# Every fourth chunk of the adjacency converted on GpSimd instead of ScalarE, in a two-layer graph kernel on one core

### What is the reference?

```python
def gnn0(x, adj, w_self, w_neigh):
    s = adj.astype(x.dtype) @ x[:, 0]
    s = jnp.where(jnp.sum(adj, axis=1) > 0, s, 0)
    return relu(x @ w_self.T + s[:, None] * jnp.sum(w_neigh, axis=1)[None, :])

def gnn1(x, adj, W_self, b_self, W_nb, b_nb, W_comb, b_comb):
    mask = (adj > 0).astype(x.dtype)
    agg = mask @ x / jnp.maximum(jnp.sum(mask, axis=1, keepdims=True), 1.0)
    combined = jnp.concatenate([x @ W_self + b_self, agg @ W_nb + b_nb], axis=-1)
    return relu(combined @ W_comb + b_comb)

x = layernorm(x + gnn0(x, adj, ...))      # x: 4096 x 256 float32
x = layernorm(x + gnn1(x, adj, ...))      # adj: 4096 x 4096 int32, 0 or 1
```

### What does the change do?

Chunks with n % 4 == 2, the first of them (n = 2) left out, are converted by GpSimd with a `tensor_copy` from int32 to fp8; the others stay with ScalarE. Each engine has its own semaphore and count; whoever waited for a chunk waits for the engine that converts it. GpSimd's transfers and its two moves are kept, each between the conversions of two groups: the waits ahead of them now stand ahead of the conversions behind them too. (`pool_mask_ready` is also added to the names of the semaphores.)

```diff
...
@@ -162,6 +162,15 @@
         def uses(n):
             return [m for m in range(n + 1) if slot_of(m) == slot_of(n)]
 
+        def by_pool(n):
+
+            return n % 4 == 2 and n > 2
+
+        def converted(engine, n):
+
+            count = len([m for m in range(n + 1) if by_pool(m) == by_pool(n)])
+            engine.wait_ge(S["pool_mask_ready" if by_pool(n) else "mask_ready"], count)
+
         block = ctx.enter_context(nc.Block())
 
         @block.sync
@@ -176,7 +185,7 @@
             for n in range(1, GROUPS * CHUNKS):
                 if len(uses(n)) > 1:
 
-                    sp.wait_ge(S["mask_ready"], uses(n)[-2] + 1)
+                    converted(sp, uses(n)[-2])
                 load(n, slot_of(n))
             for n, g in enumerate(FINAL_ORDER[:-1]):
                 for h in range(2):
@@ -202,23 +211,53 @@
             pool.dma_start(biasb[:, :], bcomb[0:1, :].broadcast_to((P, D))).then_inc(S["bcomb_in"], 16)
             for e in range(3, EARLY):
                 pool.dma_start(x_in[e], xtile[e]).then_inc(x_got[e], 16)
-            for g in range(EARLY, GROUPS):
+            def convert(g, c):
+                n = g * CHUNKS + c
+                pool.wait_ge(adj_in[slot_of(n)], 16 * len(uses(n)))
+                o = (g * JT + c * CT) * IW
+                nc.gpsimd.tensor_copy(mask8[:, o:o + CT * IW], stage[slot_of(n)], saturate=False
+                                      ).then_inc(S["pool_mask_ready"], 1)
+
+            def turned_x(g):
 
                 pool.wait_ge(S["l0_ready"], 2 * g)
                 pool.dma_start(x0T[:, :], xT[g]).then_inc(S["xT_in"], 16)
 
-            pool.wait_ge(S["row0_ready"], 4)
-            pool.dma_start(x_in[5], xtile[5]).then_inc(x_got[5], 16)
-            pool.wait_ge(S["row_ready"], 4)
-            pool.dma_start(x_in[6], xtile[6]).then_inc(x_got[6], 16)
-            pool.wait_ge(S["row_ready"], 5)
-            pool.dma_start(x_in[7], xtile[7]).then_inc(x_got[7], 16)
-
-            pool.wait_ge(S["l1_taken"], TPG)
-            nc.gpsimd.tensor_copy(own_end[0], own[0]).then_inc(S["own_moved"], 1)
-            pool.wait_ge(S["row0_ready"], 6)
-            pool.wait_ge(S["tp_ready"], 4)
-            nc.gpsimd.tensor_copy(x1_end[1], x1[1]).then_inc(S["own_moved"], 1)
+            def late_x(g):
+
+                if g == 5:
+                    pool.wait_ge(S["row0_ready"], 4)
+                else:
+                    pool.wait_ge(S["row_ready"], g - 2)
+                pool.dma_start(x_in[g], xtile[g]).then_inc(x_got[g], 16)
+
+            def move_homes():
+
+                pool.wait_ge(S["l1_taken"], TPG)
+                nc.gpsimd.tensor_copy(own_end[0], own[0]).then_inc(S["own_moved"], 1)
+                pool.wait_ge(S["row0_ready"], 6)
+                pool.wait_ge(S["tp_ready"], 4)
+                nc.gpsimd.tensor_copy(x1_end[1], x1[1]).then_inc(S["own_moved"], 1)
+                pool.wait_ge(S["own_moved"], 2)
+
+            for g in range(GROUPS):
+                if g == GROUPS - 3:
+
+                    converted(pool, g * CHUNKS - 1)
+                    pool.wait_ge(S["x1_ready"], TPG)
+                if g == GROUPS - 2:
+                    pool.wait_ge(S["x1_ready"], TPG * EARLY)
+                if g == GROUPS - 1:
+                    pool.wait_ge(S["biasb_ready"], 1)
+                    pool.wait_ge(S["wparts_ready"], 4)
+                    move_homes()
+                for c in range(CHUNKS):
+                    if by_pool(g * CHUNKS + c):
+                        convert(g, c)
+                if g + EARLY < GROUPS:
+                    turned_x(g + EARLY)
+                if EARLY - 1 <= g < GROUPS - 1:
+                    late_x(g + 1)
 
         @block.scalar
         def _(act):
@@ -243,6 +282,8 @@
 
             for g in range(GROUPS):
                 if g == GROUPS - 3:
+
+                    converted(act, g * CHUNKS - 2)
                     act.wait_ge(S["x1_ready"], TPG)
                 if g == GROUPS - 2:
                     act.wait_ge(S["x1_ready"], TPG * EARLY)
@@ -252,7 +293,8 @@
                 for c in range(CHUNKS):
                     if g == GROUPS - 1 and c == CHUNKS // 2:
                         act.wait_ge(S["own_moved"], 2)
-                    convert(g, c)
+                    if not by_pool(g * CHUNKS + c):
+                        convert(g, c)
                     if g >= 1:
                         split, first, last = SPLIT_BEHIND[g - 1]
                         if c == split:
@@ -639,7 +681,7 @@
                     pe.wait_ge(S["comb_taken"], g)
                 for j in range(first, end):
                     if j % CT == 0:
-                        pe.wait_ge(S["mask_ready"], g * CHUNKS + j // CT + 1)
+                        converted(pe, g * CHUNKS + j // CT)
                     q = j % 4 * SREP
                     last = mm(Sb[q:q + SREP, :], xs[:, j * SREP:(j + 1) * SREP],
                               mask8[:, (g * JT + j) * IW:(g * JT + j + 1) * IW],
```

More of the change, by code:

```diff
@@ L148, in build @@
             turned xT_taken l0_ready l0_taken wprod_ready wprod_taken wmax_ready wsum_ready wscale_steps
-            wscale_ready wparts_ready bcs_ready bias_steps biasb_ready mask_ready s_ready srow_ready comb_ready
+            wscale_ready wparts_ready bcs_ready bias_steps biasb_ready mask_ready pool_mask_ready s_ready srow_ready comb_ready
             comb_taken scol_ready dmax_ready rdeg_ready nb_scale_ready pre_ready u_ready st_ready mv_ready
```

### What did one profiled run look like?

How to read it: one execution, slowest core, us unless ns; L and a number is a source line. 1 busy time by engine, 2 the same in 40 slices (tenths; PEclk the granted TensorE clock), 3 DMA queues, 4 the chain that set the end, 5 groups by cost and what they waited for, 6 DMA issues and landing times.

```text
span 370.0 us, 6940 instructions
## 1 busy us (share of the span) xinstructions
PE 345.1 (93%) x2822; PEld 273.8 (74%) x2822; DVE 200.3 (54%) x732; ACT 164.9 (45%) x205; POOL 12.0 (3%) x24
## 2 busy tenths in 40 slices
PE   2979949969999999999999999999999999999993
PEld 1747724846867886886887688768896888888882
DVE  3335794665754734634551572157204999660875
ACT  2348838959549536658565645310011223310200
POOL 7000000000000000000000110000000000000000
PEclk9999987999999999999999999999999999999998
DMA  8999997999969906997998397000000021201010
GB/s 279 392 406 409 410 409 260 387 410 385 407 256 347 413 27 203 355 342 291 345 318 310 112 347 281 3 2 2 2 0 2 16 100 58 113 2 58 24 64 28
DMA packets 23455, 79.31 MB, mean 214 GB/s; under 512 B 2704, under 2 KB 3360, under 8 KB 23424
## 3 DMA queue, kind: packets, MB, share of 16 engines
q1 hardware_dynamic: 21456, 72.16, 52.0%
q0 software_dynamic: 1968, 6.71, 4.9%
HBM read 74.67 MB, written 4.19 MB: 213 GB/s over the span
## 4 chain that ended last, share of the span: by engine, by line
PE 86%; DVE 6%; DMA 5%; SPq 1%; issue 1%; ACT 0%
PE work L662 38%; PE acc L662 12%; PE L L709 9%; PE L L662 6%; DMA arena<-adjT_dram 5%; PE S L644 4%; PE L L598 4%; PE T L709 3%; PE T L662 2%; PE S L662 2%; PE S L655 2%; PE L L694 1%; SPq L170 1%; PE acc L612 1%; PE T L694 1%; DVE yhl L355 1%
## 5 line engine op out<-in xcount | busy, mean ns | idle before, releaser
L662 PE MATMUL work<-yhl,mask 128*128 128x256 f16 x1312 | 147.0, 273 | 0.0
L662 PEld LDWEIGHTS work<-yhl,mask 128*128 128x128 fp8e4 x1312 | 128.4, 98 | 16.6
L229 ACT ACTIVATE mask<-arena 128x1024 fp8e4<-128x1024 int32 x95 | 98.0, 1054 | 40.2 <-DMA arena<-adjT_dram 40.1
L662 PE MATMUL acc<-yhl,mask 128*128 128x256 f16 x384 | 44.6, 273 | 0.0
L662 PEld LDWEIGHTS acc<-yhl,mask 128*128 128x128 fp8e4 x384 | 37.0, 98 | 7.4 <-issue 3.0
L229 ACT ACTIVATE mask<-mask 128x1024 fp8e4<-128x1024 int32 x33 | 33.8, 1052 | 7.1 <-DMA mask<-adjT_dram 7.1
L235 ACT CAST x1T_hi<-T 128x512 f16<-128x512 f32 x8 | 4.7, 586 | 64.0 <-PE T L694 64.0
L394 DVE TENSOR_TENSOR x1T_lo<-T,x1T_hi 128x512 f16<-128x512 f32 x8 | 5.5, 690 | 49.5 <-ACT x1T_hi L235 49.5
L598 PE MATMUL L<-w,x0T 128*128 128x256 f32 x128 | 31.6, 397 | 0.2 <-DMA w<-w0T_dram 0.2
L270 ACT ACTIVATE mask<-mask,shift,rstd 128x256 f32<-128x256 f32 x20 | 10.4, 590 | 39.0 <-DVE shift L550 39.0
L598 PEld LDWEIGHTS L<-w,x0T 128*128 128x128 f32 x128 | 24.4, 198 | 4.2 <-DMA w<-w0T_dram 0.6
(11 more groups left out here) (130 smaller groups left out, 338.0 us busy)
## 6 DMA issues: line engine op xcount, KB each, us to landing
arena<-adjT_dram SPq DMA_DIRECT2D x95, 512.0 KB, 6.0
mask<-adjT_dram SPq DMA_DIRECT2D x33, 512.0 KB, 7.8
mask<-xtile_dram POOLq DMA_DIRECT2D x7, 512.0 KB, 8.2
out_dram<-mask SPq DMA_DIRECT2D x10, 256.0 KB, 2.1
x0T<-xT_dram POOLq DMA_DIRECT2D x3, 512.0 KB, 7.4
mask<-xtile_dram SPq DMA_DIRECT2D x1, 512.0 KB, 4.5
mask<-wc_dram POOLq DMA_DIRECT2D x1, 512.0 KB, 12.5
out_dram<-spare SPq DMA_DIRECT2D x2, 256.0 KB, 2.0
```

The lines of the kernel that those rows point to most:

```text
L229: nc.scalar.activation(mask8[:, o:o + CT * IW], stage[slot_of(n)], ACT.Sign, saturate=False).then_inc(S["mask_ready"], 1)
L662: last = mm(dst, mask8[:, o:o + P], yhl[:, (2 * j + part) * D:(2 * j + part + 1) * D], start=(clear and part == 0), stop=(stop and part == ...
```

### What were the times without the change?

| | before |
|---|---|
| time, median of 3 | 375.1 us (375.08 to 375.21) |
| profiled execution, its time / its span | 371.8 us / 370.0 us |
| TensorE busy | 345.1 us (93%) |
| VectorE busy | 200.3 us (54%) |
| ScalarE busy | 164.9 us (45%) |
| GpSimd busy | 12.0 us (3%) |
| TensorE busy in 0-18, 18-40, 40-75, 75-110 us | 10.8, 19.5, 29.0, 32.0 us |
| TensorE busy in 110-330 us | all of it |
| TensorE's granted clock in 40-75 us, and over the span | 0.90, 0.986 |
| transfers | 79.31 MB, mean 214 GB/s, 404 GB/s in 18-40 us |

### What was expected?

TensorE was taken to bound the kernel, with the adjacency stream second and nothing removed from the path. Sum: 375.1 + 0.3 (last group) + 0.5 (contention with VectorE) = 375.9 us, range 374.5 to 378.6.

### Did it help?

The edit cost 1.2% of the run time.

| | before | after |
|---|---|---|
| time, median of 7 runs each | 375.08 us | 378.55 us (377.13 to 380.24) |
| ratio | | 1.0123, 95% interval 1.0083 to 1.0162 |
| profiled execution, time / span | 371.8 / 370.0 us | 378.74 / 376.4 us |
| TensorE, VectorE, ScalarE, GpSimd busy | 345.1, 200.3, 164.9, 12.0 us | 350.3, 207.1, 135.6, 45.6 us |
| TensorE's granted clock, span / 75-110 us | 0.986 / 1.00 | 0.976 / 0.90 |

Slower by 1.2%. The ratio, 1.23% of 375.08 us, comes to 4.6 us; the medians lie 3.5 us apart. The profiled execution of before lies at the low end of its runs (371.8 us), so the two spans are 6.4 us apart, more than either figure.

A forecast was written before the change was run, and what follows sets the result against it.

The forecast's parts named there:

- The price of a conversion on GpSimd: For the 31 moved conversions: GpSimd's price taken from its float copy of the same size, 1.05 us.
- The order behind GpSimd's transfers: First gate: chunk 18 ready at 50.4 us, chunk 25 by about 55.3, just under the cast at 55.6.
- The last group: Last group's stream ends at 235 to 238 us, against a cast with 0.7 us to spare; 0.3 us counted.
- The contention with VectorE: GpSimd reads buffers while VectorE adds two at 48.7 us; one conversion in its way costs up to 1.05, 0.5 counted.
- The way to the other side: First three groups: ScalarE hands over x1T_hi and y sooner, 0.4 us each, ending at 373.9 us; chance of faster 0.14.

### Why was the prediction wrong: a delay of VectorE was counted at half a microsecond, and the clock behind it at nothing?

**The main cause.** GpSimd's conversions held up small instructions of VectorE at a place where TensorE waits for VectorE, and TensorE's clock fell behind the longer wait. In groups 1 and 2 the scaling of the inverse degrees (nb_scale, 4 numbers a partition), 0.21 us before, took 1.42 us and ended with the second of two conversions on GpSimd. VectorE makes x1 behind it, and in group 1 TensorE has nothing else to do: it waited 2.9 us for x1 in place of 1.7, and then ran at half its clock for some microseconds. In group 2 the same hold-up came with a step 0.9 to 1.3 us longer in the profiles, at full clock. The kernel before with only four conversions added on GpSimd at these two places, whose output nobody used, ran 0.79% slower (0.46 to 1.13), 3.0 us; with 1.22 us of VectorE's own work put there in their stead and GpSimd left alone it ran 0.97% slower (0.66 to 1.28), 3.6 us. The change cost 1.23% (0.83 to 1.62), 4.6 us by this ratio and 3.5 us between the medians. So a delay of VectorE's chain is enough for what the four conversions cost, and within these intervals nothing else of GpSimd's work is needed there. What the changed kernel costs beyond 0.79% is less sure; it is under what is left open.

The Trainium skill, "SBUF — State Buffer", section "SBUF: two separate sides", describes the port pair of VectorE and GpSimd as an exclusive lock, held for a whole instruction, where the other side "fully blocks"; the trace agrees (1.42 us for 0.21, ended by the conversion). Its section "Who interferes with whom" has issue order decide who waits. The trace agrees where a conversion that began at 48.9 us, beside VectorE's add of two buffers begun at 48.3, took 1.69 us for 1.04 and VectorE nothing more. By the records it does not agree in the second half of the hold-up: nb_scale began at 74.96 us, ahead of the second conversion at 75.30, and VectorE still waited for that one.

**The price of a conversion on GpSimd.** Taken as 1.05 us from its float copy; it measured 1.08 and 1.12 us in the means of the two groups and 1.04 undisturbed. Right.

**The order behind GpSimd's transfers.** Forecast: chunk 18 ready at 50.4, chunk 25 at 55.3, just ahead of a cast at 55.6; measured 50.6, 55.65 and a cast at 55.56 us. Right within 0.4 us: the margin was used up, and the cast came no later. The forecast did not look at TensorE's own wait for chunk 18, 2.2 us at 48.4; it fell into time in which TensorE had to wait for x1 anyway. With the transfers moved behind the conversions, so that none of these chunks was late, the kernel was still 0.78% (0.43 to 1.13) above the kernel before, and the four unused conversions cost 0.79% with no chunk late: order was not the main cost.

**The last group.** 0.3 us were counted because its stream would end, at 235 to 238 us, as the cast of x1T_hi was due (the terms given add up to 234.3 to 237.3). The last conversion ended at 242.2, 19.6 us after the second of the two moves, where the forecast had 19 to 22; the cast began at 242.9 us behind TensorE, and the step from group 6's column products to group 7's was 37.0 us in both. Nothing was lost. With GpSimd converting in the last three groups alone the kernel was as fast as before (ratio 0.9987, 0.9948 to 1.0025), though VectorE was held up there too (1.04 us for 0.17 in a step of the inverse root): a hold-up costs where TensorE waits for the chain, and these groups have aggregation to fill the time.

**The contention with VectorE: the step that failed.** The prediction had the right kind of cost, up to one conversion's 1.05 us, and put half of one into the sum, at 48.7 us, where VectorE adds two large buffers. There GpSimd was the one to wait. The forecast missed that instructions of the chain on 4 numbers a partition can be held up, too. It also missed that GpSimd's waits ahead of its transfers of xT fall on this chain in groups 1 and 2: such a wait ends with TensorE's layer-0 products, which are issued with the column products that start the chain. Two conversions are then due at once, and VectorE waited for both, 1.2 us. With the transfers moved, so that the conversions came as their chunks landed, two other small instructions of group 1 were held up, 0.75 and 0.96 us for 0.16 each, and TensorE waited 3.1 us. The term stood in the sum with 0.5 us and measured about 3 us (the 0.79% of the four unused conversions), of which 1.2 were VectorE's delay in group 1.

**The clock, which was not in the sum.** In group 1 TensorE's wait grew from 1.7 to 2.9 us, and behind it the granted clock was 0.51 over 78 to 85 us in the changed kernel, 1.2 GHz in place of 2.4; 16 matmuls took 3.49 us, and 1.91 before. The two parts can be told apart in the profiles. From group 1's column products to its transposes, which wait for x1, went 8.7 us before and 9.9 to 10.1 in the six kernels with the delay: 1.1 to 1.4 us for the delay. From there to the next column products went 17.6 us before, with no fall of the clock, and 19.2 to 19.9 in those six: 1.6 to 2.2 us for the clock. And the clock alone did as much: in the profile of the kernel that converts on GpSimd in the last three groups only, VectorE was not delayed (8.8 us), the clock fell all the same (0.52 over 79 to 86 us), and the second part took 20.5 us, 2.9 more. So the delay does not decide by itself. But with it the fall was there in all six profiles, and none of the 63 runs had a mean clock of 0.986 or more, which 25 of 54 runs of the kernel before had. With two unused conversions in group 1 alone the time rose by 0.78% (0.55 to 1.02), 2.9 us, where VectorE was held up by 1.2; the 1.7 us between them are what its profile gives the clock. That the longer wait makes the fall more frequent is shown by these counts; what else decides it in a single run is open. The Trainium skill, "TensorE: Matmul & The Clock Gate", says in its part on the clock gate that TensorE's clock follows how busy the engine has lately been; the rows agree in that it fell after the wait and rose while TensorE was busy.

**The way to the other side** (ScalarE, with fewer conversions, hands over sooner and the time falls to 373.9 us) did not show: ScalarE was busy 29 us less, and no group's step was shorter.

**Left open.** By the ratios the changed kernel costs 1.23%, its conversions of the first five groups alone 0.91% (0.60 to 1.22), the four unused ones 0.79%; the intervals overlap, and no run splits the rest. In the profiled execution of the changed kernel the step up to group 6's column products was 1.5 us longer behind a late stream; neither half of the change alone showed it. The runs of the changed kernel, and of that with the transfers moved, end 2.35 us above their spans, all others 1.8; these 0.55 us outside of the span are part of what the change costs, and no run told what they are.

### What carries over to other kernels?

Work moved to an idle GpSimd can be paid for by VectorE if both touch SBUF: look at which chain of VectorE runs at that time, down to its smallest instructions, and whether TensorE waits for it, and not at the busy share of either engine. Here a short VectorE instruction had to wait for as long as one GpSimd instruction takes, 1.0 us, and for 1.2 us where two came together; where TensorE waited for the chain with nothing else to do, the 1.2 us became 2.9 by the clock, and where it had other work they cost nothing that the times show. ScalarE had time here (45% busy), and nothing was gained by relieving it.

A kernel whose clock falls in some of its runs needs many runs and more than one profile: the profile of before had no fall in group 1, 12 of its 54 runs had a mean clock of 0.976 or less, and one pair of traces makes the change look like 6.4 us.

### What did the runs show of the hardware?

- One VectorE instruction on 128 x 4 words waited through both of two consecutive GpSimd conversions (1.42 us, of which 1.2 waiting), not only through the first. There the pair had begun 0.6 us ahead of it; where it had begun 0.4 us ahead, the instruction took 1.67 us.
- GpSimd's conversion of 128 x 1024 from int32 to fp8 took 1.04 us, as its float copy (1.04) and ScalarE's Sign (1.05).
- Not all of VectorE's work was held up. Beside a conversion of the changed kernel that began at 74.32 us bn_stats (x4, 1.40 us from 73.30, as before), the reciprocal (0.16) and bn_aggr (0.35) took their usual times, and so did the difference of a PSUM and an SBUF tile (0.69 us, at 56.16) beside one that began at 55.90.
- TensorE's clock fell behind the wait for x1 of group 1 in one of two profiles with a wait of 1.7 us and in all six with 2.8 us or more; in the one with 1.7 us its step took 2.8 us longer.
